# A state-space layer with its B and C convolution on TensorE, a constant matrix of decay weights, and D times x added by diagonal matrices

## The diff under test

- B and C are no longer projected and then convolved on VectorE: four copies of their weights, each scaled by one tap (`wbc`, made by GpSimd), are multiplied with x shifted by 0 to 3 tokens and summed in PSUM (`conv_bc`); ScalarE applies bias and SiLU on the way out. The projection of dt stands behind the first such group.
- VectorE applies taps to the two x blocks alone, for all four chunks ahead of the loop; the fourth chunk's taps and SiLUs leave the loop.
- `decays` has the constant matrix `below` as its stationary operand and the product with `tri` as the moving one: one matmul of 512 columns in place of four of 128.
- D times x is accumulated into y's bank by matmuls with diagonal matrices `dmat`, two of 128 columns in each half; `xdd` and GpSimd's add are gone. VectorE adds the state's term to the second tile and gates the first, GpSimd gates the second alone.
- The order of work is new: normalising chunks 2 and 3 of the sixth layer's norm moves to VectorE, the projections of x start once chunk 0 is transposed, the Exp of A_log moves to an earlier layer, and half of z's projection stands behind the first decays.

```diff
+        cwb = sb("cwb", [P, P, 4])
+        wbc = sb("wbc", [P, 4, P])
...
+            sp.dma_start(cwb[:].rearrange("p o j -> p (o j)"),
+                         I["L3_attn_conv_w"][2 * P:3 * P].rearrange("p a j -> (p a j)").partition_broadcast(P)
+                         ).then_inc(s_cw, 16)
...
+            for j in range(4):
+                g.tensor_tensor(wbc[:, j, :], wT[:, W3IN + 4 * P:W3IN + 5 * P], cwb[:, :, 3 - j],
+                                ALU.mult).then_inc(s_wbc, 1)
...
-                g.tensor_tensor(lmat[:, b % 2], below[:].unsqueeze(1).unsqueeze(1).broadcast_to([P, 2, N_HEADS3, P]),
-                                d_a[:, 2 * b:2 * b + 2, :].unsqueeze(3).broadcast_to([P, 2, N_HEADS3, P]),
+                steps = d_a[:, 2 * b:2 * b + 2, :].rearrange("p i h -> p h i")
+                g.tensor_tensor(lmat[:, b % 2], tri[:].unsqueeze(1).unsqueeze(1).broadcast_to([P, N_HEADS3, 2, P]),
+                                steps.unsqueeze(3).broadcast_to([P, N_HEADS3, 2, P]),
                                 ALU.mult).then_inc(s_lm, 1)
...
-                second = xdd[:, b % 2, 1]
-                g.tensor_tensor(second, second, yst[:, b % 2], ALU.add).then_inc(s_yd2, 1)
...
-                g.tensor_tensor(ygt[:, b % 2], ygt[:, b % 2], sz[:, 2 * b:2 * b + 2, :], ALU.mult).then_inc(s_yg, 1)
+                g.tensor_tensor(ygt[:, b % 2, 1], ygt[:, b % 2, 1], sz[:, 2 * b + 1, :], ALU.mult).then_inc(s_yg, 1)
...
+            def bc_out(c):
+
+                t = slice(CHUNK * c, CHUNK * (c + 1))
+                act.wait_ge(s_bcp, c + 1)
+                a.activation(xc[0:NSTATE, 2, t], ps[0:NSTATE, bc_bank(c), :], ACT.Silu,
+                             bias=cols[0:NSTATE, 5:6]).then_inc(s_bc, 1)
+                a.activation(cT[0:NSTATE, t], ps[NSTATE:P, bc_bank(c), :], ACT.Silu,
+                             bias=cols[NSTATE:P, 39:40]).then_inc(s_bc, 1)
...
+            ln_apply(5, 0)
+            xT_out(6, 0)
+            ln_apply(5, 1)
+            raw_out(0)
+            xT_out(6, 1)
+            xT_out(6, 2)
+            xT_out(6, 3)
+            raw_out(1)
+            act.wait_ge(s_sp1, 1)
+            a.activation(d_n, d_n, ACT.Exp).then_inc(s_actc, 1)
+            act.wait_ge(s_actc, 1)
+            a.activation(d_l, d_n, ACT.Ln, bias=1.0).then_inc(s_sp2, 1)
+            raw_out(2)
+            raw_out(3)
+            bc_out(0)
+            x_silu(0)
+            bc_out(1)
+            x_silu(1)
+            z_out(0)
+            z_out(1)
+            x_silu(2)
+            bc_out(2)
+            x_silu(3)
+            bc_out(3)
+            z_out(2)
+            z_out(3)
+            act.wait_ge(s_cum, 1)
...
-                if p == 8:
-                    convolved(3)
...
+                if layer == 5:
+                    dve.wait_ge(s_xtok, normalised(5, 1))
+                    ln_apply(5, 2)
+                    ln_apply(5, 3)
...
                 v.tensor_tensor(xs[:, t, :, :], src, d_dt[:, t, :].unsqueeze(3).broadcast_to([P, 2, N_HEADS3, HEAD3]),
-                                ALU.mult)
-                v.tensor_tensor(xdd[:, b % 2], src,
-                                dsk.unsqueeze(1).unsqueeze(3).broadcast_to([P, 2, N_HEADS3, HEAD3]),
                                 ALU.mult).then_inc(s_xs, 1)
...
-                v.tensor_tensor(ygt[:, b % 2], ps[:, ssd_bank(b), :].rearrange("p (t c) -> p t c", t=2),
-                                xdd[:, b % 2].rearrange("p t h e -> p t (h e)"), ALU.add).then_inc(s_yd, 1)
+                y = ps[:, ssd_bank(b), :].rearrange("p (t c) -> p t c", t=2)
+                v.tensor_tensor(ygt[:, b % 2, 1], y[:, 1], yst[:, b % 2].rearrange("p h e -> p (h e)"), ALU.add)
+                v.tensor_tensor(ygt[:, b % 2, 0], y[:, 0], sz[:, 2 * b, :], ALU.mult).then_inc(s_yd, 1)
...
-                if p in (0, 2, 4):
-                    taps(3, p // 2)
...
+            def conv_bc(c):
...
+                src = xT[:, CHUNK * c:CHUNK * (c + 1)].rearrange("p (b t) -> p b t", b=2)
+                acc = ps[:, bc_bank(c), :].rearrange("p (b t) -> p b t", b=2)
+                for j in range(4):
+                    mm = te.matmul(acc[:, :, j:SEQ], wbc[:, j, :], src[:, :, 0:SEQ - j], start=(j == 0), stop=(j == 3))
+                mm.then_inc(s_bcp, 1)
...
-                for h in range(2):
-                    for i in range(2):
-                        mm = te.matmul(ps[:, 4 + p % 2, P * (2 * h + i):P * (2 * h + i + 1)],
-                                       lmat[:, b % 2, i, 2 * half + h, :], tri[:], start=True, stop=True)
-                mm.then_inc(s_lp, 1)
+                te.matmul(ps[:, 4 + p % 2, :], below[:], lmat[:, b % 2, 2 * half:2 * half + 2, :, :],
+                          start=True, stop=True).then_inc(s_lp, 1)
...
+            x_transpose(6, 0)
+            project_x(0)
+            x_transpose(6, 1)
+            x_transpose(6, 2)
+            conv_bc(0)
+            x_transpose(6, 3)
+            project_dt()
+            for c in range(1, NC):
+                project_x(c)
+            conv_bc(1)
+            project_z(0)
+            project_z(1)
+            conv_bc(2)
+            pe.wait_ge(s_a, 1)
+            apair = d_a.rearrange("p (b two) h -> p b two h", two=2)
+            te.matmul(ps[:, 7, 64:96], below[:], apair[:, :, 0, :], start=True, stop=True)
+            te.matmul(ps[:, 7, 96:128], tri[:], apair[:, :, 1, :], start=True, stop=True).then_inc(s_cum, 1)
+            conv_bc(3)
             x_tokens(0)
             scores(0)
             decays(0)
             decays(1)
+            project_z(2)
+            project_z(3)
...
+                for i in range(2):
+                    at = D_INNER * i + P * half
+                    te.matmul(ps[:, ssd_bank(b), at:at + P], xc[:, half, P * (2 * b + i):P * (2 * b + i + 1)],
+                              dmat[:, half, :], start=(p % 2 == 0 and i == 0), stop=False)
```

More of the change, by code:

```diff
@@ L366, in build @@
         s_sz = sem("ssd_silu_z_ready")
[L367 to L370, removed]
+        s_cw = sem("ssd_bc_tap_columns_loaded")
+        s_wbc = sem("ssd_bc_tap_weights_ready")
+        s_xp = sem("ssd_x_projected_in_psum")
+        s_raw = sem("ssd_x_projected_ready")
+        s_bcp = sem("ssd_bc_conv_in_psum")
+        s_conv = sem("ssd_x_conv_done")
+        s_xc = sem("ssd_x_silu_ready")
+        s_bc = sem("ssd_bc_silu_ready")
         s_xsp = sem("ssd_x_transposed")
@@ L471, in _ @@
                              I["L3_attn_conv_w"][P * k:P * (k + 1)].rearrange("p a j -> p (a j)")).then_inc(s_cols, 16)
+            for r in (0, NSTATE):
+                sp.dma_start(cols[r:r + NSTATE, 39:40],
+                             I["L3_attn_conv_b"][2 * P + NSTATE:3 * P].rearrange("(p a) -> p a", a=1)).then_inc(s_cols, 16)
             for k in range(2):
@@ L914, in _ @@
             xnT_out(3)
[L915 to L921, removed]
             def z_out(c):
@@ L928, in z_out, with raw_out @@
                                  ACT.Silu).then_inc(s_sz, 1)
-            def convolved(c):
+            def raw_out(c):
+                for k in range(2):
+                    act.wait_ge(s_xp, 2 * c + k + 1)
+                    a.activation(xraw[:, k, CHUNK * c:CHUNK * (c + 1)], ps[:, x_bank(c, k), :], ACT.Copy).then_inc(s_raw, 1)
+            def bc_out(c):
[5 more added lines that the diff above has]
+                             bias=cols[NSTATE:P, 39:40]).then_inc(s_bc, 1)
@@ L940, in _ @@
[L940 to L955, removed]
@@ L1359, in _ @@
             v.scalar_tensor_tensor(out=d_n, in0=d_v, scalar=-1.0, in1=d_v, op0=ALU.mult, op1=ALU.min).then_inc(s_sp1, 1)
+            taps(1, 0)
             dve.wait_ge(s_ea, 1)
@@ L1364, in _ @@
             v.tensor_tensor(d_a, d_dt, head4(hd[:, 2, :]), ALU.mult).then_inc(s_a, 1)
-            taps(0, 2)
-            for c in (1, 2):
-                for k in range(3):
+            taps(1, 1)
+            for c in (2, 3):
+                for k in range(2):
                     taps(c, k)
@@ L1880, in _, with project_x @@
                 mm.then_inc(s_out, 1)
[L1882 to L1885, removed]
+            keep_clock(2)
+            def project_x(c):
                 pe.wait_ge(s_xT, 6 * NC + c + 1)
[L1887 to L1892, removed]
-                if c == 0:
[L1894 to L1904, removed]
@@ L1905, in _ @@
-            for c in range(NC):
+                if c:
+                    pe.wait_ge(s_raw, 2)
+                if c >= 2:
+                    pe.wait_ge(s_xT, 6 * NC + (2, 4)[c - 2])
+                for k in range(2):
+                    te.matmul(ps[:, x_bank(c, k), :], wT[:, W3IN + P * (2 + k):W3IN + P * (3 + k)],
+                              xT[:, CHUNK * c:CHUNK * (c + 1)], start=True, stop=True).then_inc(s_xp, 1)
+            def conv_bc(c):
+                if c == 0:
+                    pe.wait_ge(s_wbc, 4)
+                else:
+                    pe.wait_ge(s_raw, 6 if c == 3 else 4)
```

(24 more changed lines are left out.)

64 lines of the change are left out of this document (36 added, 28 removed).

## The computation

```python
zxbcdt = u @ W_in.T
z = zxbcdt[..., :D_INNER]
xBC = zxbcdt[..., D_INNER:D_INNER + CONV_DIM]
dt = jax.nn.softplus(zxbcdt[..., D_INNER + CONV_DIM:] + dt_bias)
xc = lax.conv_general_dilated(xBC.transpose(0, 2, 1), conv_w, window_strides=(1,),
                              padding=[(D_CONV - 1, 0)], feature_group_count=CONV_DIM, ...)   # 4 causal taps
xBC = _silu(xc.transpose(0, 2, 1) + conv_b)
x, Bm, Cm = ...                       # 256, 64 and 64 channels of xBC
Y_diag = jnp.einsum('bcln,bcsn,bchls,bcshp->bclhp', Cr, Br, L, xs)      # L = exp(_segsum(A dt)), xs = x dt
...
y = (Y_diag + Y_off).reshape(b, s, NHEADS, HEADDIM)
y = y + x * D[:, None]
y = y.reshape(b, s, D_INNER)
y = y * _silu(z)
y = y * lax.rsqrt(jnp.mean(y * y, axis=-1, keepdims=True) + EPS) * norm_w
return y @ W_out.T
```

## The kernel as it stood

| what | value |
|---|---|
| median of 3 runs | 543.28 us (542.92 to 544.46) |
| the profiled execution: time, span | 542.98 us, 541.3 us |
| TensorE matmul, busy | 459.0 us, 85% |
| VectorE, busy | 330.0 us, 61% |
| ScalarE, busy | 222.1 us, 41% |
| GpSimd, busy | 205.0 us, 38% |
| chain that ended last, by engine | PE 60%, DVE 18%, POOL 9%, ACT 6%, issue 5% |
| tap adds (L1346, all 36) | 34.7 us busy on DVE, 5% of the chain |
| the layer's loop | about 438 to 508 us from the span's start |

### One profiled run, no edit

How to read it: one execution, slowest core, us unless ns; L and a number is a source line. 1 busy time by engine, 2 the same in 40 slices (tenths; PEclk the granted TensorE clock), 3 DMA queues, 4 the chain that set the end, 5 groups by cost and what they waited for, 6 DMA issues and landing times.

```text
span 541.3 us, 7464 instructions
## 1 busy us (share of the span) xinstructions
PE 459.0 (85%) x2575; PEld 344.9 (64%) x2575; DVE 330.0 (61%) x872; ACT 222.1 (41%) x442; POOL 205.0 (38%) x272
## 2 busy tenths in 40 slices
PE   4788989899977999999999897792669868998892
PEld 2457559567873776666666796391536746887772
DVE  1787965299437783223333057766848979857584
ACT  1325643784150355333333221027175942363434
POOL 3596795000043791000000026577133025664624
PEclk9999999999968999999999998797667977999898
DMA  7920000200000000212220000000000000000002
GB/s 146 243 48 2 0 2 23 80 1 2 1 0 0 2 0 2 51 52 59 71 75 1 2 1 1 0 2 0 0 0 2 0 0 1 2 0 2 1 2 78
DMA packets 22718, 12.93 MB, mean 24 GB/s; under 512 B 5644, under 2 KB 22424, under 8 KB 22680
## 3 DMA queue, kind: packets, MB, share of 16 engines
q1 hardware_dynamic: 22680, 12.45, 9.0%
HBM read 11.40 MB, written 1.05 MB: 23 GB/s over the span
## 4 chain that ended last, share of the span: by engine, by line
PE 60%; DVE 18%; POOL 9%; ACT 6%; issue 5%; DMA 1%; SPq 1%; POOLq 0%; DVEq 0%; ACTq 0%
PE ps L1755 6%; PE ps L1780 6%; DVE arena_b L1346 5%; PE ps L1783 5%; PE ps L1808 3%; PE ps L1595 3%; PE ps L1637 3%; POOL rstd L552 3%; PE ps L1602 3%; PE ps L1655 2%; PE ps L1645 2%; PE ps L1731 2%; PE ps L1830 2%; PE ps L1487 1%; PE ps L1515 1%
## 5 line engine op out<-in xcount | busy, mean ns | idle before, releaser
L550 POOL TENSOR_SCALAR nmr<-mv 128x4 f32<-128x4 f32 x32 | 7.6, 238 | 210.6 <-DVE mv L1076 209.5
L1248 DVE TENSOR_TENSOR arena_a<-ps,arena_b 128x320 f32<-128x320 f32 (+1 forms) x64 | 31.4, 492 | 65.1 <-PE ps L1783 55.5
L869 ACT ACTIVATE arena_b<-ps 128x320 f32<-128x320 f32 (+1 forms) x64 | 27.7, 435 | 59.9 <-PE ps L1780 59.8
L1780 PE MATMUL ps<-arena_b,arena_a 128*128 128x320 f32 x128 | 45.5, 437 | 1.9 <-DVE arena_a L1248 1.0
L1081 DVE TENSOR_SCALAR x_tok<-x_tok,mv,rstd 128x128 f32<-128x128 f32 x72 | 33.3, 521 | 19.6 <-POOL nmr L553 19.5
L1071 DVE TENSOR_TENSOR x_tok<-ps,x_tok 128x512 f32<-128x512 f32 x20 | 13.6, 679 | 39.4 <-PE ps L1808 20.1
L1755 PE MATMUL ps<-arena_a 128*128 128x320 f32 x128 | 35.9, 433 | 0.6 <-DVE arena_a L1248 0.6
L552 POOL TENSOR_TENSOR rstd<-rstd,mhalf 128x4 f32<-128x4 f32 x32 | 34.6, 1080 | 2.7
L1346 DVE SCALAR_TENSOR_TENSOR arena_b<-arena_a,cols,arena_b 128x510 f32<-128x510 f32 (+2 forms) x36 | 34.7, 965 | 1.3
L621 POOL TENSOR_TENSOR arena_a<-arena_a 128x640 f32<-128x640 f32 x16 | 27.4, 1746 | 18.6 <-DVE arena_a L1221 15.1
L728 ACT ACTIVATE x_tok<-x_tok,nmr,rstd 128x128 f32<-128x128 f32 x56 | 23.2, 482 | 25.9 <-POOL nmr L553 25.9
(11 more groups left out here) (281 smaller groups left out, 1084.3 us busy)
## 6 DMA issues: line engine op xcount, KB each, us to landing
arena_a<-in_L_ffn_w SPq DMA_DIRECT2D x16, 192.0 KB, 2.9
arena_a<-in_L_ffn_w SPq DMA_DIRECT2D x8, 224.0 KB, 2.3
x_tok<-in_L_attn_x SPq DMA_DIRECT2D x4, 256.0 KB, 7.2
out<-x_tok SPq DMA_DIRECT2D x4, 256.0 KB, 2.3
arena_a<-in_L_ffn_w SPq DMA_DIRECT2D x2, 256.0 KB, 6.7
arena_a<-in_L_attn_W_q SPq DMA_DIRECT2D x1, 512.0 KB, 5.2
arena_a<-in_L_attn_W_k SPq DMA_DIRECT2D x1, 512.0 KB, 6.9
arena_a<-in_L_attn_W_v SPq DMA_DIRECT2D x1, 512.0 KB, 6.7
```

The source lines that it names most:

```text
L869: a.activation(esil[dst, n % 2, :], ps[src, 4 + n % 2, 0:HALF_SLOTS], ACT.Silu).then_inc(s_sil, 1)
L1248: v.tensor_tensor(eh[r, e % 2, j, HALF_SLOTS * hb:HALF_SLOTS * (hb + 1)], ps[r, (6 if full else 4) + m % 2, 0:HALF_SLOTS], esil[r, m % 2, ...
L1780: te.matmul(ps[:, 4 + n % 2, 0:HALF_SLOTS], ew13[e % 2][:, P * j:P * (j + 1)], rhs, start=True, stop=True).then_inc(s_eh1, 1)
```

## Timing with the edit

The edit saved 1.1% of the run time.

The changed kernel took 536.8 us (median of 4 runs, 533.4 to 541.2) beside 543.1 us for the kernel before (542.8 to 544.5). The ratio is 0.989, with a 95% interval of 0.985 to 0.993, so it is faster by 6 us, give or take 2. A second measurement on another chip gave 537.6 us against 543.0, ratio 0.990 (0.987 to 0.993). The runs of the changed kernel spread over 8 us, those of the kernel before beside them over 2 us; the experiments come back to that. An execution that took over 1.5% longer than the fastest of its kernel, at a lower clock, counts in the medians here and not in the ratios.

A forecast was written before the change was run, and what follows sets the result against it. VectorE's taps were taken to set the pace ahead of the loop, and TensorE the loop once the taps are out. From 543.3 us, minus 5 for the loop, plus 0.5, gave about 539 us, range 531 to 546.

The forecast's parts named there:

- the pace of the loop: First three sequences of the loop: without taps, TensorE's pace, about 7.6 us each, 23 in all, 6 us less.
- The price of the D matmuls: In each half of a loop sequence: four more matmuls by the D matrices cost TensorE some 0.5 us.
- the gain on the decays: In each half: 8 decay instructions give way to 2 of 512 columns, gaining 0.2 us.
- the other sequences: Loop's other five: pay 0.5 us each, get part back from VectorE and GpSimd; 1 us, leaving the loop's gain 5.
- the stretch ahead of the loop: Taps start some 3 us sooner, the dt wait cancels it; loop opens at 438 us, perhaps 2 us later.
- The wait at dt: Ahead of the loop: dt projection waits behind eight 512-column instructions, 7 us in which VectorE runs out of work.
- z ahead of the exponentials: At the loop's opening: the last of z's projection stands ahead of the exponentials; no size of its own given.
- The strongest way to the other side: Ahead of the loop: low clock, engines end some 7 us later; loop gains only 3; 547 us; slower given 0.18.

The follow-up runs named there:

- the first trace: The profiled execution of the changed kernel, 533.4 us, from the measurement with median 536.8 us against 543.1 for the kernel before.
- the second trace: The changed kernel once more, with no edit: 537.6 us against 543.0 for the kernel before, ratio 0.990.

## Looking back

### Why the prediction was right, and where its steps missed

It said 539 us, in a range of 531 to 546, and the kernel took 536.8 (536.8 and 537.6 in two measurements; before 543.1 and 543.0).

**The main cause of the measured outcome.** VectorE no longer applies the taps to B and C, and with the room that this made the last chunk's taps stand ahead of the loop. The loop's first three sequences fell from 28.9 to 22.9 us, in four traces of the changed kernel alike (one without its fillers, one with more of them); the rest of the loop and what follows gained 0.6 us. With the last chunk's taps and their SiLUs put back in the loop, and nothing else, these three sequences took 27.3 us and the kernel 539.5 us, 1.9 more than the changed kernel beside it; the two intervals just touch, and 1.3 of the 4.4 us in that trace come from a slow opening that the taps did not cause. With three of the four B and C taps merely left out of the kernel before, it took 538.4 us against 543.0 (ratio 0.991, 0.987 to 0.994). This is the strongest evidence: freeing VectorE of these adds gives some 5 us by itself.

**Right: the pace of the loop.** The prediction said that without the taps a sequence goes at TensorE's pace, 7.6 us, and three take 23. Measured were 7.66 and 22.9, with TensorE busy for all of the time. The price of the D matmuls held too: four instructions cost 0.45 us a half, 0.5 forecast (with them left out, a sequence took 6.77 us).

**Wrong: the gain on the decays.** The prediction gave each half 0.2 us for two decay instructions in place of eight. At full clock the eight took 1.16 us and the two take 1.12, so the new form is worth 0.04 us a half. The pace came out right all the same, as the changed kernel's 7.66 us is 6.77 and the D matmuls' 0.89.

**Right in the sum, by luck in part: the other sequences.** The prediction charged the five later sequences 1 us in all, net, and put the whole loop at 5 us of gain. The four that follow the first three did grow, from 32.9 to 34.3 us; two of them, with no taps in either kernel, went from 7.2 and 6.8 to 7.7 us each. But the eighth, up to the last transpose of y, fell from 9.9 to 8.0. There TensorE waited 1.4 us for VectorE in the kernel before and then ran at a low clock: the same 16 matmuls of the output projection took 3.33 us, and 1.95 in the changed kernel. The gate, of which GpSimd does only the second tile, fell from 1.27 to 0.73 us. So the five gained 0.6 us, and the loop 6.6. The clock's part in that was not forecast.

**Incomplete: why the taps cost so much.** The prediction named only VectorE's time. Of the 28.9 us TensorE waited 3.3; in the other 25.6 it worked at a mean clock of 0.78, where the changed kernel has 1.00. A part of the taps' price comes through the clock: TensorE waits for VectorE behind the taps, and is then slow for some microseconds. In the kernel before, a wait of 2.6 us for VectorE was followed by four matmuls that took 1.19 us in place of 0.71. With the taps back in the changed kernel's loop a wait of 1.5 us was followed by a pair of matmuls that took 1.86 us in place of 1.12, in a sequence that had no taps. Filling TensorE's pause ahead of the loop in the kernel before gave the first sequence full clock, but only 1.3 us over three sequences, and nothing in the total (543.2 us). So the clock at the opening alone does not make the gain.

**Wrong in both terms, right in the sum by luck: the stretch ahead of the loop.** The prediction let the taps start 3 us sooner, then let VectorE run dry for up to 7 us behind the convolution group ahead of the dt projection, and the loop open at 438 us or 2 later. Reckoned from the norm ahead of the layer, the taps started 4.0 us sooner (9.1 us after it, 13.0 before). The wait at dt was 2.7 us (idles of 1.6 and 1.1), because the group ran at full clock in 3.6 us. The step that missed is the carrying over of the slow clock of the old kernel (0.55 and 0.67 from 395 to 415 us) to a new order of work: in the changed kernel it was 0.94 and 1.00 in the first trace and 1.00 twice in the second, with TensorE busy for all or nearly all of 395 to 405 us, where the old kernel had it busy for 6.9 us. Other executions had the slow clock there, as the next point says. The last taps ahead of the loop then ended 5.4 us sooner after the norm. That gain was lost again behind them: from these taps to the loop it takes 7.3 us, 2.1 before, as ScalarE's list holds the last SiLUs, the rest of z and the Exp table load there, while VectorE idles for 5.9 us. The prediction named z ahead of the exponentials, and gave it no number. Net, the loop's first product came 0.2 us sooner after the norm, 1.4 us in the second trace, where the prediction had it at the same time or 2 us later.

**The strongest way to the other side** was a clock that stays low ahead of the loop. It occurred in part. Seven traces share the code of this stretch but for fillers. In four the clock from 405 to 415 us was 1.00; in the other three, with the last taps back in the loop, with the D matmuls left out, and with fillers ahead of the loop, it was 0.66, 0.66 and 0.72, though TensorE had no gap there. The dt projection took 4.0 to 4.7 us in them, 3.6 in the first changed trace, and the twelve projection instructions behind it 7.7 to 8.4 us in place of 5.4. These three took 48.6, 47.7 and 49.6 us from the norm to the loop, 46.9 in the kernel before. So a slow clock there goes with 0.8 to 2.7 us more than in the kernel before, about the 2 us that the prediction kept for it, and the 7 us did not come.

**Left open.** What D on TensorE gains over D on VectorE and GpSimd was not measured; the D matmuls themselves cost 3.6 us (536.9 us with them and 533.3 without, both with fillers in the pause ahead of the loop). The new order of work was not tested by itself either. How the 6 us divide between waiting and clock can't be cut sharply, as the one brings on the other.

The Trainium skill, in "TensorE: Matmul & The Clock Gate", section "What's actually happening", says that the default state is throttled and that activity releases the throttle. The traces agree in part: the loop of the changed kernel, where TensorE has no gap, runs at 1.00 (2.4 GHz), and a window near 0.5 (1.2 GHz) comes after a pause, as the 0.54 behind 3.1 us without the D matmuls. But the 0.66 to 0.72 of 405 to 415 us came with TensorE busy throughout, and the same pause can also leave the clock at 1.00, as told below.

### What to carry to other kernels

When a helper engine's work sits in the loop of a kernel whose TensorE is nearly full, count its price as the wait plus the slow matmuls behind it, and look at the granted clock of each window before and after. Taking work away from TensorE can give nothing if the clock falls behind a pause ahead of the loop: without the D matmuls 0.9 us a sequence was saved and nothing in the total, until the same pause of 3.1 us was filled, and then the kernel took 533.3 us where the one with the D matmuls took 536.9. In the changed kernel itself the same fillers gave nothing. One trace is not a kernel: cut at the same events, the stretch ahead of the loop took from 45.5 to 49.6 us with the same code. After moving work off the engine that ended last ahead of a loop, follow the chain from there: here ScalarE's list in program order gave back the 5 us that the taps had won.

### What the runs showed of the hardware that was not expected

**The same code runs at different clocks.** Three executions of the changed kernel took 533.4, 537.9 and 541.2 us at mean granted clocks of 0.956, 0.953 and 0.939. The transposes of an x chunk in the first layer show it best; before, and changed:

```profile
15.68 1.06 PE L1487 MATMUL ps<-ident,x_tok 128*128 128x128 f32 x4
```

```profile
13.21 0.60 PE L1518 MATMUL ps<-ident,x_tok 128*128 128x128 f32 x4
```

Nothing in the change touches them. The same page of the Trainium skill, in the same section, says that the number of slow matmuls at a kernel's start varies from run to run with the same kernel; the second trace of the changed kernel, with the lead gone, agrees.

**The same pause, two outcomes.** TensorE pauses for 3.12 us ahead of the loop in the changed kernel and in the one without D matmuls. In the first the clock was 1.00 afterwards, in three traces; in the second it was 0.54 in the next 11 us. The D matmuls are not what decides it: with them, and the last taps back in the loop, the same pause of 3.12 us was followed by matmuls at the slow price (2.07 us for a pair that takes 1.12) and 0.81 over the first sequence. Of the five traces with this pause, the two that fell behind it are the two whose clock had already been at 0.66 from 405 to 415 us, some 25 us earlier; five traces don't show that the one brings the other. Over the whole span, the four runs of the second had mean clocks of 0.932 to 0.941, the twelve of the first 0.939 to 0.959. What makes the difference was not settled.

**VectorE is slowed beside GpSimd.** Three tap adds take 2.3 us when GpSimd is still. Beside its building of decay matrices they took 5.3 us, and GpSimd's two instructions 4.4, where the quickest of that kind took 1.89 each; timeline of the kernel before:

```profile
407.57 2.31 DVE L1346 SCALAR_TENSOR_TENSOR arena_b<-arena_a,cols,arena_b 128x510 f32<-128x510 f32 x3
...
413.39 4.43 POOL L658 TENSOR_TENSOR arena_a<-below,arena_b 128x1024 f32<-128x1024 f32 x2 [14.92 <-DVE arena_b L1364]
...
413.80 5.34 DVE L1346 SCALAR_TENSOR_TENSOR arena_b<-arena_a,cols,arena_b 128x510 f32<-128x510 f32 x3
```

The Trainium skill, in "SBUF — State Buffer", section "SBUF: two separate sides", says that VectorE and GpSimd share a pair of ports and that an instruction which takes it holds it to its end, with the other blocked. The rows fit that: VectorE's adds here stretch by 3.0 us. It would also explain why taps in the loop, beside GpSimd, took 4.7 us where they take 2.3 alone.
